# Where a Mamba chunk's output meets the residual: an add on VectorE, or an identity matmul on TensorE and a copy on ScalarE

### Which function is being tuned?

```python
def _mamba(x, ...):
    u, z = split(x @ in_w.T)
    u = silu(conv(u) + conv_b)
    dt, Bm, Cm = ...                     # from u @ xproj_w.T
    h_t = exp(dt * A) * h_(t-1) + dt * Bm * u      # 512 channels x 16 states
    y = sum over states of h_t * Cm, + u * D
    return (y * silu(z)) @ out_w.T       # back to width 256
...
return res + out_fwd + out_bwd
```

### What was edited?

TensorE accumulates a fifth product into each 128 x 256 block of the out projection, the identity times the tile of `resid`, and ScalarE copies the sum from PSUM over `resid`. `add_out` of VectorE is gone. Before its first product TensorE waits until earlier chunks are written back.

```diff
             def out_project(c, half, dst):
                 d = CHUNKS[c][1]
+                need(pe, resid_added, 2 * c)
                 pe.wait_ge(gt_copied, MI * (c + 1))
                 for t in range(2):
                     tb = 2 * half + t
                     for m in range(MI):
-                        mm = pe.matmul(dst[:, t * DM:(t + 1) * DM], dtu_s[slot_of(c)][:, m, tb * P:(tb + 1) * P],
-                                       out_w[:, d, m, :], start=(m == 0), stop=(m == MI - 1))
+                        pe.matmul(dst[:, t * DM:(t + 1) * DM], dtu_s[slot_of(c)][:, m, tb * P:(tb + 1) * P],
+                                  out_w[:, d, m, :], start=(m == 0), stop=False)
+                    mm = pe.matmul(dst[:, t * DM:(t + 1) * DM], ident[:, :], resid[:, chunk_start(c) // P + tb, :],
+                                   start=False, stop=True)
                 mm.then_inc(out_projected, 1)
...
+            def write_back(c, half, src):
+                act.wait_ge(out_projected, 2 * c + half + 1)
+                t = chunk_start(c) // P + 2 * half
+                act.copy(resid[:, t:t + 2, :], src.rearrange("p (t d) -> p t d", t=2)).then_inc(resid_added, 1)
...
                     if i == 4:
                         copy_gated(y, 2, SIDE_A)
                         copy_gated(y, 3, SIDE_B)
+                    if i == 6:
+                        write_back(y, 0, SIDE_A)
+                    if i == 7:
+                        write_back(y, 1, SIDE_B)
...
             tail_deviation(1)
             r = 0
+            write_back(last, 0, SIDE_A)
+            write_back(last, 1, SIDE_B)
...
-            def add_out(c, half, src):
-                dve.wait_ge(out_projected, 2 * c + half + 1)
-                r = tiles_of(chunk_start(c) // P + 2 * half, 2)
-                dve.tensor_tensor(r, r, src[:, :], ALU.add).then_inc(resid_added, 1)
...
-                if c > 0:
-                    if i == 5:
-                        add_out(c - 1, 0, SIDE_A)
-                    if i == 6:
-                        add_out(c - 1, 1, SIDE_B)
...
             tail_normalise(1)
-            add_out(NCH - 1, 0, SIDE_A)
-            add_out(NCH - 1, 1, SIDE_B)
             dve.wait_ge(resid_added, 2 * NCH)
```

### What does the profiler show before the change?

The page is one execution under the profiler, slowest core; times in us unless marked ns, Lnnn a source line. Parts: engine busy times, 40 slices in busy tenths (PEclk is TensorE's granted clock), DMA queues, the critical chain, the costliest instruction groups (busy, mean ns, idle before and its releaser), DMA issues.

```text
span 1245.2 us, 13347 instructions
## 1 busy us (share of the span) xinstructions
PE 1002.9 (81%) x4502; PEld 678.8 (55%) x4502; DVE 1005.5 (81%) x1145; ACT 639.2 (51%) x1033; POOL 886.3 (71%) x418
## 2 busy tenths in 40 slices
PE   6566996897699779859967996797675688989998
PEld 6334554655464565537545654654463665666554
DVE  1767898999999999999899999989999966454231
ACT  2357575467556655755675565557543421323332
POOL 2358989888998988899898989989998823111000
PEclk9966988898799689879977997998686689999999
DMA  8013444444544444444444454454575300000011
GB/s 236 0 61 128 138 143 165 138 145 144 172 135 142 156 157 153 131 162 142 154 155 145 137 182 140 138 167 137 173 256 178 127 1 1 1 1 1 1 34 34
DMA packets 85631, 149.73 MB, mean 120 GB/s; under 512 B 11873, under 2 KB 17719, under 8 KB 85145
## 3 DMA queue, kind: packets, MB, share of 16 engines
q1 hardware_dynamic: 85180, 148.37, 36.2%
q10 hardware_dynamic: 384, 0.52, 0.1%
HBM read 146.24 MB, written 2.62 MB: 120 GB/s over the span
## 4 chain that ended last, share of the span: by engine, by line
PE 52%; DVE 17%; issue 8%; POOL 7%; ACT 5%; DMA 3%; SPq 0%; POOLq 0%; DVEq 0%; ACTq 0%
PE psum L636 15%; PE psum L703 11%; DVE psum L1381 9%; PE psum L967 4%; PE psum L679 4%; DVE state L1388 4%; PE psum L644 3%; POOL state L538 3%; DMA b_bc<-bc_scratch 3%; PE psum L893 3%; POOL state L527 2%; PE psum L869 2%; PE psum L942 2%; DVE state L1381 2%; PE psum L856 2%
## 5 line engine op out<-in xcount | busy, mean ns | idle before, releaser
L527 POOL TENSOR_TENSOR state<-dtu,b_bc 128x1024 f32<-128x1024 f32 x256 | 597.6, 2357 | 71.3 <-PE psum L703 71.2
L703 PE MATMUL psum<-ident,state 128*128 128x128 f32 x2048 | 316.8, 313 | 183.7 <-DVE state L1388 172.3
L703 PEld LDWEIGHTS psum<-ident,state 128*128 128x128 f32 x2048 | 277.9, 163 | 278.1 <-DVE state L1388 155.6
L1078 ACT ACTIVATE psum<-dt,a_neg 128x512 f32<-128x512 f32 x512 | 332.5, 682 | 186.3 <-DVE state L1388 152.3
L1381 DVE TENSOR_TENSOR_SCAN psum<-psum,state 128x512 f32<-128x512 f32 x176 | 205.3, 1212 | 20.1 <-ACT psum L1078 16.5
L1381 DVE TENSOR_TENSOR_SCAN psum<-psum,carry,state 128x512 f32<-128x512 f32 x176 | 215.8, 1272 | 5.7 <-ACT psum L1078 4.7
L1388 DVE TENSOR_TENSOR state<-psum,c_bc 128x1024 f32<-128x1024 f32 x176 | 215.3, 1223 | 5.5
L636 PE MATMUL psum<-normT,fold_w 128*128 128x512 f32 x448 | 201.5, 592 | 0.2 <-ACT normT L1004 0.2
L538 POOL TENSOR_TENSOR state<-state,c_bc 128x1024 f32<-128x1024 f32 x80 | 188.4, 2356 | 13.7 <-issue 13.7
L636 PEld LDWEIGHTS psum<-normT,fold_w 128*128 128x128 f32 x448 | 80.6, 190 | 81.5 <-issue 81.5
L1381 DVE TENSOR_TENSOR_SCAN state<-psum,carry,state 128x512 f32<-128x512 f32 x80 | 98.0, 1267 | 6.0 <-ACT psum L1078 6.0
(11 more groups left out here) (128 smaller groups left out, 1121.8 us busy)
## 6 DMA issues: line engine op xcount, KB each, us to landing
b_bc<-bc_scratch SPq DMA_DIRECT2D x256, 256.0 KB, 3.6
c_bc<-bc_scratch SPq DMA_DIRECT2D x256, 256.0 KB, 3.7
w<-in_w SPq DMA_DIRECT2D x2, 1024.0 KB, 8.0
out<-resid SPq DMA_DIRECT2D x8, 256.0 KB, 2.1
conv_bc<-in_f_conv_w SPq DMA_DIRECT2D x1, 1024.0 KB, 8.6
conv_bc<-in_b_conv_w SPq DMA_DIRECT2D x1, 1024.0 KB, 12.0
proj_w<-in_proj_w SPq DMA_DIRECT2D x1, 635.2 KB
ids<-in_ids SPq DMA_DIRECT2D x1, 512.0 KB
```

Of the source, the lines that this page charges most:

```text
L527: pool.tensor_tensor(state[:, n % RING, :, :], dtu_s[slot_of(c)][:, 2 * pair:2 * pair + 2, :], b_bc[:, r, :].unsqueeze(1).to_broadcast([P, ...
L703: mm = pe.matmul(y_block(t, m2), state[:, n % RING, m2, t * P:(t + 1) * P], ident[:, :], is_transpose=True, start=(opens and t % 2 == 0 an ...
L1078: act.activation(banks[:, m2, :], dt_s[slot_of(c)][:, m, :], ACT.Exp, scale=a_neg[:, d, q, m:m + 1]).then_inc(decay_ready, 1)
```

### How long did it take before?

| | before |
|---|---|
| median of 3 runs | 1247.61 us (1247.06 to 1247.88) |
| profiled execution: its own time, its span | 1246.95 us, 1245.2 us |
| PE busy | 1002.9 us (81%) |
| PEld busy | 678.8 us (55%) |
| DVE busy | 1005.5 us (81%) |
| ACT busy | 639.2 us (51%) |
| POOL busy | 886.3 us (71%) |
| mean granted TensorE clock | 0.88 |
| DVE busy in 523 to 664 us, in the loop | 134.11 of 141 us |
| PE busy in 523 to 664 us | 112.55 of 141 us |

### Faster or slower?

Change in run time: +1.3%.

The changed kernel takes 1267.46 us (median of 4, 1263.4 to 1268.62), beside 1247.74 us for the kernel before (median of 4, 1247.06 to 1253.38). The ratio is 1.013, with a 95% interval from 1.0095 to 1.0166: slower, by 20 us between the two medians and by about 16 us (1.3% of 1247.61) by the ratio, where 11.7 had been forecast. The forecast range was 1254 to 1264 us; the median lies 3.5 us above it, the ratio's time of 1263.8 us just within.

What follows compares the result with a forecast made beforehand. TensorE was taken to pace the stretch from the out projections through the next u projections, though VectorE is busiest. Terms 10.4 - 1.0 + 2.3 = +11.7 us gave 1259.3 us, range 1254 to 1264.

Steps and rivals of the forecast that it cites:

- TensorE, not VectorE, sets the pace where the output meets the residual: From the out projections through the next chunk's u projections: TensorE paces, so removing VectorE's 1.35 us of adds only lengthens its wait.
- Four identity matmuls cost 1.73 us in each of six chunks: Out projection of the second to seventh chunk: four added matmuls stand on TensorE's chain, 6 x 1.73 = 10.4 us more.
- The rest of a chunk stays as it was: Loop outside the out and u projections: unstated assumption of no change, with no term in the sum.
- The eighth chunk, which projects no u, gains 1.0 us: Eighth chunk: VectorE paces it and may save up to 1.35 us without its adds; counted as 1.0 us.
- The end costs 2.3 us: Last out projection, after the loop: four more matmuls on the chain at its lower speed, 9.15 / 16 x 4 = 2.3 us.
- VectorE may pace the loop after all, 1239 us: Whole loop: if VectorE paces it, 10.8 us of adds fall away less 2.3 at the end; faster got 0.04.
- ScalarE's wait for the out projection: ScalarE's copy in the loop: waiting for the out projection might delay a decay and add waits; smaller risk, no size given.

### Why the direction was right and the size too small

The change moved the add of the residual from VectorE to TensorE, as four more matmuls a chunk, and cost 14 to 20 us, by which executions of the kernel before one takes, where 11.7 had been forecast. In what follows the first half of a chunk is the stretch from its unit 1 to its unit 17, with the out projection in it, and the second half the stretch from there to the next chunk's unit 1. About half of what the loop lost is TensorE's added work on the path that paces a chunk, 1.73 us a chunk; the other half, 1.6 us a chunk, is TensorE's clock, which now falls to half rate earlier, on work that the other engines wait for.

**TensorE, not VectorE, sets the pace where the output meets the residual.** This held. VectorE is busy for 134 of 141 us in the middle of the loop, but with its two adds a chunk taken away and ScalarE copying in their place, and nothing added on TensorE, the halves of a chunk stayed at 56.9 and 55.8 us and the kernel took 0.9969 (0.9939 to 1.0) of the time before. VectorE's 1.35 us a chunk turned into waiting.

**Four identity matmuls cost 1.73 us in each of six chunks.** This held: each is a step of 0.43 us in the chain of waits, and the six stretches that hold them grew by 1.73 to 1.80 us, 10.7 us together against 10.4 forecast.

**The rest of a chunk stays as it was.** This step failed. The sum had no term for the second halves, which got no new work. The second halves grew by 1.56 to 1.65 us each, 9.7 us in all, nearly as much as the matmuls themselves, and this is the 9 us by which the forecast of 11.7 us fell short of the 21.1 between the traces. Beside all 36 executions of the kernel before, whose median of 1253.05 us is 6 us above the traced one, the shortfall is only 3 us; whether the slower executions of the kernel before lose part of the same time in their second halves, no trace shows. The cause there is TensorE's clock. After the same idle time of 2.29 us, eight state sums took 1.95 us in place of 1.09 and the dt projection, at a granted clock of 0.50 in place of 0.64, 3.78 in place of 2.99: the half clock came earlier in the work. TensorE then handed a state buffer to GpSimd later (a wait of 4.00 us in place of 2.33), and VectorE waited for GpSimd's drive (1.26 us in place of 0.24) and for dt (0.54 us in place of none). TensorE's delay of 1.65 us so went through almost whole.

Two experiments bear this out. With the matmuls alone put into the kernel before, VectorE's adds kept, the same second halves of 57.4 us came out, with the clock falling at the same place; so TensorE's added work brings it about, and neither the copy nor VectorE's release. With the changed kernel given repeated work in TensorE's gap ahead of those state sums, the dt projection took 1.98 us and the second half 54.8 us, with more work in it; so the clock, and not the amount of work, makes the second half long. But then the slow stretch at the start of the next chunk grew, where it lies on the chain too (62.6 us for a first half of 58.6), and the period of 116.0 us stayed on average. Only with that second gap partly filled as well did the time come down: 1254.74 us, 1.0028 (0.9999 to 1.0056) of the time before against 1.013 (1.0095 to 1.0166) for the plain change, with 4.3 us more TensorE work a chunk. Of the 12.9 us between these two traces 6.4 were won in the six chunks and 4.5 behind the last mark, and the period fell to 113.4 us only in the last of them. So the main cause of the measured time is TensorE work on its critical stretch, 1.73 us a chunk, together with a slow clock that falls on paced work once the chunk's schedule shifts, 1.6 us a chunk.

The trace of the kernel before already had the sign: the last out projection took 9.15 us where twice the work of one in the loop would be 6.9. It was used for the end alone. The question "where in a chunk is the clock low, and what hangs on that work" was not asked of the loop, where the mean granted clock was 0.78 to 0.82 in the second halves. The Trainium skill, "TensorE: Matmul & The Clock Gate", section "HAM oscillation — how this bites in real kernels", describes a kernel in which TensorE, waiting once in every tile, falls to half rate once in every tile. The traces agree: the slow stretch came back in every chunk, behind the wait of 1.93 or 2.29 us, and when that wait was filled the one behind the next long wait (4.84 us) grew.

**The eighth chunk, which projects no u, gains 1.0 us.** It did not: 53.89 us became 54.15. In it VectorE waited 1.3 us for a transfer of C, which it had not before, about what it had saved. With the copy alone that half took 53.48 us.

**The end costs 2.3 us.** 1.9 was measured, and that it came near is luck. The forecast took the mean of a group of which only the first part ran at half clock; the matmuls added behind it mostly ran at full clock, 0.59 us for two records as in the loop. With the same four matmuls put into the kernel before, its adds kept, the end took 1.2 us less than without them, because the last out projection ran at full clock there. Over all eight traces the end took 240.4 to 244.8 us, so a single pair of traces does not give its price.

**VectorE may pace the loop after all, 1239 us.** The strongest rival fell: with the adds gone and no work put on TensorE the time was 1248.78 us, and the halves did not shorten. **ScalarE's wait for the out projection** was given as a smaller risk; it waited 18.5 us in all for it within 200 to 1000 us and delayed nothing in the six chunks, since with the matmuls alone in the kernel before, where ScalarE has no such wait, the halves were the same.

What stays open: why the clock falls exactly where it does, since behind the same idle time of 2.29 us the dt projection took 3.78 us with four identity matmuls a chunk and 1.98 with two, so the gap alone does not decide it and the filled gap may have helped by shifting the work; why the times of the kernel before fall into two groups; and why the periods come out near 112.7, 116.0 and 119.4 us while the work between them grew in finer steps. Two matmuls gave a mean period of 116.0 us as four did, by a slow stretch at another place, and six gave 119.4 only in the last three periods. That the schedule settles against the rhythm of the clock's own changes is argued from these numbers, not shown.

### What carries over to other kernels?

Work taken off the busiest engine is worth only what that engine waits less; ask which engine the chain of waits runs on in the stretch, and here moving 1.35 us a chunk off VectorE was worth nothing while 1.73 us on TensorE cost twice its length, 3.4 us a chunk between the traces. When TensorE's work in a repeated stretch is shifted, price the clock as well: read, group by group, where it runs at half rate, and ask whether an engine waits for that work. The mean clock of the stretch is not enough; it was 0.81 in a second half of either kernel. Where TensorE idles ahead of paced work, harmless repeated work in its long gaps paid here, but filling one gap alone only lengthened the slow stretch behind the next. Compare several executions of each kernel, and see in which part of their spread the traced one lies.

### What did the runs show of the hardware that was not expected?

The changed kernel with more TensorE work was faster: 4.3 us a chunk of repeated work took it from 1267.46 to 1254.74 us. In a first and a second half near the end of the loop the granted clock was 1.00 in place of 0.97 in the first, and 0.88 in place of 0.82 in the second.

The cost of added TensorE work was not proportional: 0.87 and 1.73 us a chunk both gave periods of 116.0 us on average, from 112.7, and 2.6 us gave 119.4 in the last periods. And the 36 executions of one and the same kernel before fell into two groups, 1243.6 to 1247.9 us and 1251.3 to 1257.7 us; both groups came up in either of the two later series. There the mean granted clock was 0.880 to 0.884 in the lower group and 0.873 to 0.880 in the upper. A few executions of each kernel would have misjudged a difference of half a per cent.
